# Expert blocks of a macaron layer: three PSUM banks for the up projections, downs three groups behind them

## Chip, cores and metric

The kernel runs on one core of a Trainium2 chip. The metric is the device time of the whole program in microseconds. Times within one program's executions agree to a few tenths of a per cent; the median of three runs is given.

## What is computed

The input x is 32 sequences of 256 tokens with 128 features, 8192 tokens in all. Three residual steps follow each other:

```
x = x + 0.5 * ffn(layernorm(x))
x = x + attention(layernorm(x))          # 16 heads of 8, with a Gaussian prior on the scores
x = x + 0.5 * ffn(layernorm(x))

ffn: logits = x @ gate.T + bias          # 8 FFN experts and 4 zero experts
     top 2 of the 12, softmax over the two
     h_e = silu(x @ w1[e]);  y_e = h_e @ w2[e]        # 128 -> 256 -> 128
     out = sum of w_e * y_e over the FFN experts + (weight of zero experts) * x
```

## The kernel before, in words

**Blocks and groups.** The 64 tiles of 128 tokens are cut into ten segments (`SEG`), five for each of the two ffn steps. The tokens of a segment are sorted by expert: POOL scatters their rows with indirect DMAs into a buffer `xg` in memory (L985), and after the experts it gathers the results back from `yg` (L999). The sorted rows are cut into groups of 256 slots, each of one expert. The ten segments have 15, 15, 23, 23, 23, 23, 23, 23, 19 and 11 groups, 198 in all (`G0` is the running sum). One segment's groups are one expert block. Blocks 0 and 1 run before the attention, blocks 2 to 7 between the turns of the attention over its batches (`PHASES`), blocks 8 and 9 after it. While a block runs, the next segment is routed: `plan` lists at which group step DVE does which part (norms, top 2, ranks, slots), and where PE turns and gates tokens. Blocks 4, 8 and 9, which have nothing or little to route, are the exceptions.

**One group.** Five engines pass a group on:

- SP loads two groups' rows, transposed, into `x_cols`, a ring of six groups (`load_cols`, L369). A load waits until the ups that used its place are done.
- PE computes `up` (L519 to L521, twelve matmuls in two halves) into a PSUM bank `U[n % 2]`, of which there are two, 0 and 1. It waits for the load and until the silu that read this bank is over (`hi_ready`).
- ACT computes `silu` twice from the bank, to `h_f` in fp32 (L838, a ring of three) and to `h_hi` in bf16 (L840, a ring of four). The first waits for `up_done` and for the low part of three groups earlier.
- DVE subtracts the two to `h_lo` (`low_part`, L1339, a ring of four).
- PE computes `down` (L534, L536, L537, twelve matmuls) into a bank `Y[n % 2]`, of which there are two, 2 and 3. It waits for `lo_ready` and until the y that was in the bank is copied (`y_ready`).
- ACT copies the bank to `y_rows` (`take_y`, L847, a ring of six). It waits for `down_done` and for the store that used the place.
- SP stores two groups of `y_rows` to `yg` (`store_y`, L380).

**Orders.** Each engine's order is written out by hand, and an engine that waits holds up all that stands behind the wait. At step g of a block, PE does up(g), then down(g-2), then what the plan has for routing; ACT does silu(g), then take_y(g-2); DVE does low_part(g), then its routing; SP loads group g and stores what is `AHEAD` = 9 steps behind. POOL's scatters and gathers beside a block are each released by a count of `y_ready` (`beside_block`), so that they are spread over the block.

**Around a block.** The first two ups of blocks 2 to 7 are issued in the attention turn ahead of the block, in its last step, after a count of `exp_done`. The attention uses the eight banks in its own way; `banks_left` waits at a block's step 1 until the attention's last readers are done, and `banks_back` waits after the block for its last silu and its last y. The attention puts a batch's turned columns, and its projected q and k, into bank `M[0]` = 6, read by ACT and DVE (`turn_tokens_of`, `project`, `high_part`, `low_part_of` and others); batch 0's are made in block 1, at steps 12 and 14.

Of the kernel before, what the change touches and what calls it, by code (L numbers as in the profile page):

```python
# [16 lines left out]
ALU = mybir.AluOpType  # L17
ACT = mybir.ActivationFunctionType
AX = mybir.AxisListType

P = 128


def wait(eng, sem, value):

    if not (isinstance(value, int) and value <= 0):
        eng.wait_ge(sem, value)
# [16 lines left out]
def build(nc, x, wq, bq, wk, bk, wv, bv, wo, bo, lam, gate, ebias, w1, w2, ident, tri, prior, out, reach):  # L44
# [3 lines left out]
    L = prior.shape[0]  # L48
    H, HD = 16, 8
    TILES = N // P  # L50
    NBATCH = N // L
# [10 lines left out]
    GS = 256  # L62
    groups = [(2 * n * P + FE * (GS - 1)) // GS for _, n in SEG]
# [5 lines left out]
    RX, RY = 6, 6  # L69
# [14 lines left out]
    G0 = through(groups)  # L84
# [70 lines left out]
    with ExitStack() as ctx:  # L155
# [16 lines left out]
        ident_f = sb("ident_f", [P, P])  # L172
# [87 lines left out]
        a_xn = sb("a_xn", [P, KT, D])  # L260
# [63 lines left out]
        def _(sp):  # L324
# [62 lines left out]
                sp.dma_start(out_tiles[:, t0:t0 + nt, :], xv[:, t0:t0 + nt, :]).then_inc(out_stored, 16)  # L387

            out_tiles = out.rearrange("(n p) d -> p n d", p=P)
            AHEAD = RX + 3  # L390

            def experts(q, begun=0, b=None):
                for g in range(groups[q] + AHEAD):
# [59 lines left out]
            sp.wait_ge(out_stored, 16 * (NSEG - HALF))  # L453


        U, Y, GR, TF = (0, 1), (2, 3), 4, 7
        ST, MX, PV, M = (0, 1), (2, 3, 4), 5, (6, 7)
        RK = 256

        @block.tensor  # L460
        def _(pe):
# [47 lines left out]
            def up(q, g, e):  # L509
                n = G0[q] + g  # L510
                m = E0[q] + g
                pe.wait_ge(cols_in[m // 2 % (RX // 2)], 16 * (m // RX + 1))
                wait(pe, C["hi_ready"], n - 1)
                hi, lo = (x_cols[:, m // 2 % (RX // 2), part, bass.ts(m % 2, GS)] for part in range(2))
                for c in range(2):
                    o = banks[:, U[n % 2], bass.ts(c, GS)]
                    w_hi = w_all[:, bass.ds(e + c * P, P)]
                    w_lo = w_all[:, bass.ds(e + 256 + c * P, P)]
                    pe.matmul(o, w_hi, hi, start=True, stop=False)  # L519
                    pe.matmul(o, w_hi, lo, start=False, stop=False)  # L520
                    mm = pe.matmul(o, w_lo, hi, start=False, stop=True)  # L521
                mm.then_inc(C["up_done"], 1)
# [22 lines left out]
            def experts(q, nxt=None, b=None, held=None):  # L545
                ng = groups[q]
                at = plan(nxt)
                begun = 0 if held is None else 2
                held = held or first_owners(q)
                for g in range(ng + 2):  # L550
                    if begun <= g < ng:
                        up(q, g, held[g])
                    if g == 1 and b is not None:
                        banks_left(b)
                    if g % 8 == 7 and g + 1 < ng:
                        held.update(zip(range(g + 1, g + 9), load_owners(q, g + 1)))
                    if 2 <= g < ng + 2:
                        down(q, g - 2, held.pop(g - 2))
                    for what, i in at.get(g, ()):
                        if what == "turn":  # L560
                            turn_tokens(nxt, i)
                        if what == "gate":
                            gate_logits(nxt, i)
                        if what == "ranks":
                            count_ranks(nxt)
                    if q == 1 and g == 12:
                        turn_tokens_of(0)
                    if q == 1 and g == 14:
                        project(0)
# [7 lines left out]

            def banks_back(q, nxt=None):

                pe.wait_ge(C["hi_ready"], G0[q + 1])  # L580
                pe.wait_ge(C["y_ready"], G0[q + 1])
                if nxt:
                    pe.wait_ge(R["xtf_ready"], K0[nxt + 1])
                    pe.wait_ge(R["ranks_read"], nxt + 1)
# [4 lines left out]
            def turn_tokens_of(b):  # L589

                wait(pe, A["xn_ready"], b + 1)
                wait(pe, A["kq_ready"], b)
                wait(pe, A["x_added"], b - 3)
                for t in range(KT):
                    mm = pe.transpose(banks[:, M[0], bass.ts(t, P)], a_xn[:, t, :], ident_f[:])
                mm.then_inc(A["xn_turned"], 1)

            def project(b):

                wait(pe, A["xt_ready"], b + 1)  # L600
                for which, w_hi, w_lo in ((0, wq_hi, wq_lo), (1, wk_hi, wk_lo)):
                    o = banks[:, M[0], bass.ts(which, L)]
                    pe.matmul(o, w_hi[:], a_xt_hi[:], start=True, stop=False)
                    pe.matmul(o, w_hi[:], a_xt_lo[:], start=False, stop=False)
                    mm = pe.matmul(o, w_lo[:], a_xt_hi[:], start=False, stop=True)
                mm.then_inc(A["kq_done"], 1)
# [83 lines left out]
            def turn(b, par, ahead=True, main=True, behind=True, then=None, held=None):  # L690

                nxt = 1 - par
                for s in range(8):
# [5 lines left out]
                    if raws:  # L699
                        prior_to_raws(rb, v)  # L700
                    if s == 7 and then:
                        pe.wait_ge(A["exp_done"], 16 * b + 15 + G0[then] % 2)
                        up(then, 0, held[0])
                    if s == 0:
                        if behind:
# [90 lines left out]
                turn(b, b % 2, ahead=b < NBATCH - 1, then=then, held=held)  # L796
            turn(NBATCH, 0, ahead=False, main=False)

            experts(8, 9)
            experts(9)  # L800

# [2 lines left out]
        def _(act):  # L804
# [24 lines left out]
            def by_parity(ap, slots=False):  # L829

                return ap.rearrange("p (c s j) -> p c j s" if slots else "p (c j s) -> p c j s", c=2, j=2)

            def silu(q, g):
                n = G0[q] + g
                wait(act, C["up_done"], n + 1)
                wait(act, C["lo_ready"], n - 2)
                u = by_parity(banks[:, U[n % 2], :], True)
                act.activation(by_parity(h_f[:, n % 3, :]), u, ACT.Silu)  # L838
                wait(act, C["down_done"], n - 3)
                act.activation(by_parity(h_hi[:, n % 4, :]), u, ACT.Silu).then_inc(C["hi_ready"], 1)  # L840

            def take_y(q, g):
                n = G0[q] + g
                wait(act, C["down_done"], n + 1)
                m = E0[q] + g
                wait(act, y_out[m // 2 % (RY // 2)], 16 * (m // RY))
                act.activation(y_rows[:, m % RY].rearrange("p j d -> p (j d)"), banks[:, Y[n % 2], 0:GS],  # L847
                               ACT.Copy).then_inc(C["y_ready"], 1)

            def experts(q, nxt=None, zero=()):  # L850
                ng = groups[q]
                at = plan(nxt)
                for g in range(ng + 2):
                    if g < ng:
                        silu(q, g)
                    if 4 <= g:
                        for i in zero[g - 4:g - 3]:
                            add_zero_expert(*i)
                    if 2 <= g < ng + 2:
                        take_y(q, g - 2)  # L860
                    for what, i in at.get(g, ()):
                        if what == "turn":
                            token_cols(nxt, i)
                        if what == "weigh":
                            weigh(nxt)
                    if q == 1 and g == 12:
                        token_cols_of(0)
                    if q == 1 and g == 14:
                        high_part(0)
# [10 lines left out]
            def token_cols_of(b):  # L880

                wait(act, A["xn_turned"], b + 1)
                wait(act, A["v_done"], b)
                act.activation(a_xt_hi[:], banks[:, M[0], 0:L], ACT.Copy).then_inc(A["xt_hi_ready"], 1)

            def high_part(b):

                wait(act, A["kq_done"], b + 1)
                wait(act, kq_out, 32 * b)
                for which in range(2):  # L890
                    i = act.activation(kq_hi[:, which, :], banks[:, M[0], bass.ts(which, L)], ACT.Identity,
                                       bias=bias_col[:, which:which + 1])
                i.then_inc(A["kq_hi_ready"], 1)

# [252 lines left out]
        def _(dve):  # L1147
# [252 lines left out]
            n = [0]  # L1400
# [101 lines left out]
            def token_low(b):  # L1502

                wait(dve, A["xt_hi_ready"], b + 1)
                dve.tensor_tensor(a_xt_lo[:], banks[:, M[0], 0:L], a_xt_hi[:], ALU.subtract).then_inc(A["xt_ready"], 1)

            def low_part_of(b):

                wait(dve, A["kq_hi_ready"], b + 1)
                for which in range(2):  # L1510
                    i = dve.scalar_tensor_tensor(kq_lo[:, which, :], banks[:, M[0], bass.ts(which, L)],
                                                 bias_col[:, which:which + 1], kq_hi[:, which, :], ALU.add, ALU.subtract)
                i.then_inc(A["kq_ready"], 1)

# [110 lines left out]
```

## Time and profile before

| | |
|---|---|
| median of three runs | 1262.03 us (1259.41 to 1264.59) |
| the profiled execution, own time | 1262.34 us |
| its span in the profile | 1260.4 us |
| mean granted TensorE clock | 0.908 |
| busy in the span: PE, DVE, ACT, POOL | 960.1, 909.2, 717.3, 628.9 us |
| up's matmuls L519, of 396 | 114.5 us busy, 289 ns each |
| down's matmuls L534, of 792 | 158.6 us busy, 229 ns each |
| silus L838 and L840, 198 each | 119.9 and 120.1 us busy |
| low parts L1339, 198 | 135.2 us busy, 687 ns each |
| copies of y L847, 198 | 78.2 us busy, 396 ns each |

PE is TensorE, DVE VectorE, ACT ScalarE, POOL GpSimd, and SP issues DMAs; SPq is SP's DMA issue. Matmuls overlap in PE's pipeline, so twelve records of 0.2 to 0.3 us take about 0.66 us together. In a timeline a line has the start, the duration, the engine, the line of the kernel, the operation and, in brackets, how long the engine was idle before it and what ended that, as the trace infers it. "remote" and "issue" stand for releasers that the trace doesn't name.

### The profile page before, as it was taken

The page shows a single profiled execution, that of the slowest core. Times are in us where ns is not written, and L with a number is a line of the kernel's source. Part 1 is how long each engine was busy: PE and PEld are TensorE (multiplying, and loading weights), DVE is VectorE, ACT ScalarE, POOL GpSimd, SP SyncE. Part 2 cuts the span into 40 slices and gives each one's busy share as a digit, 9 for nine tenths or more (in the row PEclk, how much of TensorE's full clock was granted, in tenths as well). Part 3 has the DMA queues.
Part 4 walks back from the last instruction along what each step waited for, and adds up shares of the span by engine and source line. Part 5 has one row for each costly group of instructions (what it writes and reads, how often), then busy time and mean ns, then how long its engine had stood idle before and what let it go on. Part 6 is the DMA issues. An engine that isn't in the chain of part 4 may idle for free.

```text
span 1260.4 us, 37278 instructions
## 1 busy us (share of the span) xinstructions
PE 960.1 (76%) x13558; PEld 635.8 (50%) x13558; DVE 909.2 (72%) x2405; ACT 717.3 (57%) x1486; POOL 628.9 (50%) x699
## 2 busy tenths in 40 slices
PE   2286678888888888887888888888888988773623
PEld 2275534475444664565446644446644556452513
DVE  6688668888888878854889688889697887432504
ACT  2174556578655776576556775557674666532413
POOL 2656645433554645455445445545544445565362
PEclk9988669999999999898999999999898999665866
DMA  8744362353221642164214621124511346153424
GB/s 245 212 112 105 100 187 59 72 120 107 56 64 50 129 123 64 49 134 131 63 52 112 151 58 53 56 55 119 149 51 52 87 80 154 60 109 78 123 58 136
DMA packets 219022, 125.26 MB, mean 99 GB/s; under 512 B 119872, under 2 KB 209069, under 8 KB 218592
## 3 DMA queue, kind: packets, MB, share of 16 engines
q1 hardware_dynamic: 202464, 93.99, 28.8%
q0 software_dynamic: 16384, 28.89, 9.1%
q8 instruction: 116, 1.90, 0.6%
q14 instruction: 58, 0.48, 0.1%
HBM read 36.25 MB, written 65.31 MB: 81 GB/s over the span
## 4 chain that ended last, share of the span: by engine, by line
PE 42%; DVE 30%; issue 14%; another core or an unknown queue 5%; ACT 5%; DMA 1%; POOL 1%; SPq 1%; DVEq 0%; POOLq 0%; ACTq 0%
DVE row_max L1478 12%; PE banks L645 8%; PE banks L674 4%; PE banks L620 3%; PE banks L537 3%; DVE h_lo L1339 3%; PE banks L534 3%; PE banks L477 3%; PE banks L521 3%; PE banks L536 3%; PE banks L519 2%; PE banks L686 2%; PE banks L520 2%; ACT probs L912 2%
## 5 line engine op out<-in xcount | busy, mean ns | idle before, releaser
L912 ACT ACTIVATE probs<-banks 128x512 f32<-128x512 f32 x512 | 278.7, 596 | 226.3 <-PE banks L645 220.6
L985 POOL DMA_INDIRECT xg<-xs,slots x256 | 259.0, 1012 | 284.0 <-PE banks L645 136.1
L999 POOL DMA_INDIRECT big<-yg,slots x256 | 254.1, 993 | 237.1 <-PE banks L645 114.7
L1478 DVE TENSOR_REDUCE row_max<-banks 128x2 f32<-128x512 f32 x512 | 329.2, 685 | 55.9 <-PE banks L645 50.4
L1339 DVE TENSOR_TENSOR h_lo<-h_f,h_hi 128x512 bf16<-128x512 f32 x198 | 135.2, 687 | 167.6 <-ACT h_hi L840 124.8
L534 PE MATMUL banks<-w_all,h_hi 128*128 x792 | 158.6, 229 | 64.5 <-issue 24.4
L674 PE MATMUL banks<-probs,v_op 128*32 128x256 f32 x2048 | 191.1, 402 | 5.4 <-ACT ot_sb L905 4.5
L838 ACT ACTIVATE h_f<-banks 128x512 f32<-128x512 f32 x198 | 119.9, 606 | 116.1 <-PE banks L521 87.0
L645 PE MATMUL banks<-band_parts,thirds 96*32 96x296 bf16 (+2 forms) x4096 | 182.2, 287 | 0.0
L620 PE MATMUL banks<-q_op,k_op 32*128 32x256 bf16 x1024 | 141.7, 285 | 43.2 <-ACT probs L912 18.3
L612 PE MATMUL banks<-k_op,q_in 32*128 32x256 bf16 x1024 | 148.9, 287 | 28.1 <-DVE row_max L1478 20.3
L519 PE MATMUL banks<-x_cols,w_all 128*128 128x256 bf16 x396 | 114.5, 289 | 56.3 <-DVE w_all L1412 19.2
L537 PE MATMUL banks<-w_all,h_lo 128*128 x792 | 153.8, 229 | 4.2 <-issue 4.2
L536 PE MATMUL banks<-w_all,h_hi 128*128 x792 | 154.3, 229 | 2.9 <-issue 2.8
L847 ACT ACTIVATE y_rows<-banks 128x256 f32<-128x256 f32 x198 | 78.2, 396 | 104.0 <-PE banks L537 53.3
L645 PEld LDWEIGHTS banks<-band_parts,thirds 96*32 96x32 bf16 x4096 | 99.6, 98 | 60.5 <-issue 60.5
L534 PEld LDWEIGHTS banks<-w_all,h_hi 128*128 128x128 bf16 x792 | 81.2, 102 | 86.7 <-issue 82.5
L840 ACT ACTIVATE h_hi<-banks 128x512 bf16<-128x512 f32 x198 | 120.1, 607 | 0.0
L521 PE MATMUL banks<-x_cols,w_all 128*128 128x256 bf16 x396 | 114.3, 289 | 4.0 <-issue 3.9
L520 PE MATMUL banks<-x_cols,w_all 128*128 128x256 bf16 x396 | 114.5, 289 | 3.0 <-issue 2.9
L620 PEld LDWEIGHTS banks<-q_op,k_op 32*128 32x128 bf16 x1024 | 48.8, 92 | 117.6 <-issue 98.0
L674 PEld LDWEIGHTS banks<-probs,v_op 128*32 128x32 f32 x2048 | 80.0, 115 | 20.0 <-issue 15.5
(173 smaller groups left out, 1655.8 us busy)
## 6 DMA issues: line engine op xcount, KB each, us to landing
yg<-y_rows SPq DMA_DIRECT2D x94, 256.0 KB
q_in<-kq_kept SPq DMA_DIRECT2D x96, 64.0 KB
k_op<-kq_kept SPq DMA_DIRECT2D x96, 64.0 KB
xg<-zeros SPq DMA_DIRECT2D x2, 2944.0 KB
xg<-xs,slots POOLq DMA_INDIRECT x256
big<-yg,slots POOLq DMA_INDIRECT x256
kq_kept<-kq_hi SPq DMA_DIRECT2D x32, 128.0 KB
kq_kept<-kq_lo SPq DMA_DIRECT2D x32, 128.0 KB
```

Source lines behind the costliest of these rows:

```text
L521: mm = pe.matmul(o, w_lo, hi, start=False, stop=True)
L534: pe.matmul(o, h_hi[:, n % 4, cols], w_hi, start=c == 0 and j == 0, stop=False, skip_group_check=True)
L536: pe.matmul(o, h_hi[:, n % 4, cols], w_lo, start=False, stop=False, skip_group_check=True)
L537: mm = pe.matmul(o, h_lo[:, n % 4, cols], w_hi, start=False, stop=c == 1, skip_group_check=True)
L620: return pe.matmul(banks[:, ST[u % 2], bass.ts(k, L)], k_op[r:r + 32, par, g, bass.ts(kt, P)], q_op[r:r + 32, g, :], start=k == 0, stop=Tr ...
L645: return pe.matmul(banks[32 * r:32 * r + 32, bank, :].rearrange("p (k c) -> p k c", k=2)[:, :, c0:c1], thirds[:], bc(band_parts[:, first:f ...
L674: mm = pe.matmul(banks[32 * j:32 * j + 32, PV, bass.ts(k, L)], v_op[:, par, kt, J * (2 * gp + k) + j, :], probs[:, w // 2 % 2, j, bass.ts( ...
L912: act.activation(probs[:, q % 2, u % 4, :], banks[:, ST[u % 2], :], ACT.Exp).then_inc(A["exp_done"], 1)
L985: pool.indirect_dma_start(xg[q], bass.IndirectOffsetOnAxis(slots[:, q % 4, c, t:t + 1], 0), xs[:, q % 2, t, :], None, bounds_check=CAP[q] ...
L999: pool.indirect_dma_start(y_back[:, i, c, :], None, yg[q], bass.IndirectOffsetOnAxis(slots[:, q % 4, c, t:t + 1], 0)).then_inc(gathered[i] ...
L1339: dve.tensor_tensor(h_lo[:, n % 4, :], h_f[:, n % 3, :], h_hi[:, n % 4, :], ALU.subtract).then_inc(C["lo_ready"], 1)
L1478: dve.tensor_reduce(row_max[:, gp, :, qt, j], banks[:, MX[(16 * b + v) % 3], :].rearrange("p (k c) -> p k c", k=2), AX.X, ALU.max).then_in ...
```

## The change

The banks of the ups are three, 0, 1 and 6, and `up_bank` numbers them; for block 9 the count goes on from block 8. An up waits for the silu three groups earlier. PE does down(g-3) in place of down(g-2) behind up(g), ACT does take_y(g-4) in place of take_y(g-2) behind silu(g), and SP's stores stand eleven steps behind the loads. The Y banks, `x_cols`, `h_f`, `h_hi`, `h_lo` and `y_rows` keep their numbers. Since bank 6 is now used by the ups, batch 0's columns in block 1 go to bank 7 (`cols_bank`), the end of block 1 waits for that batch's `kq_ready`, and block 8 waits for the last `x_added` of the attention. The first up ahead of a block no longer tells odd from even in its count of `exp_done`. In `high_part`, `low_part_of`, `token_low`, `project` and the column copies `M[0]` becomes `cols_bank(b)`, of which the two on PE are shown.

```diff
--- before.py
+++ after.py
...
@@ -387,7 +387,7 @@
                 sp.dma_start(out_tiles[:, t0:t0 + nt, :], xv[:, t0:t0 + nt, :]).then_inc(out_stored, 16)
 
             out_tiles = out.rearrange("(n p) d -> p n d", p=P)
-            AHEAD = RX + 3
+            AHEAD = RX + 5
 
             def experts(q, begun=0, b=None):
                 for g in range(groups[q] + AHEAD):
...
@@ -453,9 +453,18 @@
             sp.wait_ge(out_stored, 16 * (NSEG - HALF))
 
 
-        U, Y, GR, TF = (0, 1), (2, 3), 4, 7
+        U, Y, GR, TF = (0, 1, 6), (2, 3), 4, 7
         ST, MX, PV, M = (0, 1), (2, 3, 4), 5, (6, 7)
         RK = 256
+        BEHIND = 3
+
+        def up_bank(q, g):
+
+            return U[(g + (groups[8] if q == 9 else 0)) % 3]
+
+        def cols_bank(b):
+
+            return M[0] if b else M[1]
 
         @block.tensor
         def _(pe):
...
@@ -510,10 +519,10 @@
                 n = G0[q] + g
                 m = E0[q] + g
                 pe.wait_ge(cols_in[m // 2 % (RX // 2)], 16 * (m // RX + 1))
-                wait(pe, C["hi_ready"], n - 1)
+                wait(pe, C["hi_ready"], n - 2)
                 hi, lo = (x_cols[:, m // 2 % (RX // 2), part, bass.ts(m % 2, GS)] for part in range(2))
                 for c in range(2):
-                    o = banks[:, U[n % 2], bass.ts(c, GS)]
+                    o = banks[:, up_bank(q, g), bass.ts(c, GS)]
                     w_hi = w_all[:, bass.ds(e + c * P, P)]
                     w_lo = w_all[:, bass.ds(e + 256 + c * P, P)]
                     pe.matmul(o, w_hi, hi, start=True, stop=False)
...
@@ -547,15 +556,15 @@
                 at = plan(nxt)
                 begun = 0 if held is None else 2
                 held = held or first_owners(q)
-                for g in range(ng + 2):
+                for g in range(ng + BEHIND):
                     if begun <= g < ng:
                         up(q, g, held[g])
                     if g == 1 and b is not None:
                         banks_left(b)
                     if g % 8 == 7 and g + 1 < ng:
                         held.update(zip(range(g + 1, g + 9), load_owners(q, g + 1)))
-                    if 2 <= g < ng + 2:
-                        down(q, g - 2, held.pop(g - 2))
+                    if g >= BEHIND:
+                        down(q, g - BEHIND, held.pop(g - BEHIND))
                     for what, i in at.get(g, ()):
                         if what == "turn":
                             turn_tokens(nxt, i)
...
@@ -577,6 +586,8 @@
 
             def banks_back(q, nxt=None):
 
+                if q == 1:
+                    pe.wait_ge(A["kq_ready"], 1)
                 pe.wait_ge(C["hi_ready"], G0[q + 1])
                 pe.wait_ge(C["y_ready"], G0[q + 1])
                 if nxt:
...
@@ -592,14 +603,14 @@
                 wait(pe, A["kq_ready"], b)
                 wait(pe, A["x_added"], b - 3)
                 for t in range(KT):
-                    mm = pe.transpose(banks[:, M[0], bass.ts(t, P)], a_xn[:, t, :], ident_f[:])
+                    mm = pe.transpose(banks[:, cols_bank(b), bass.ts(t, P)], a_xn[:, t, :], ident_f[:])
                 mm.then_inc(A["xn_turned"], 1)
 
             def project(b):
 
                 wait(pe, A["xt_ready"], b + 1)
                 for which, w_hi, w_lo in ((0, wq_hi, wq_lo), (1, wk_hi, wk_lo)):
-                    o = banks[:, M[0], bass.ts(which, L)]
+                    o = banks[:, cols_bank(b), bass.ts(which, L)]
                     pe.matmul(o, w_hi[:], a_xt_hi[:], start=True, stop=False)
                     pe.matmul(o, w_hi[:], a_xt_lo[:], start=False, stop=False)
                     mm = pe.matmul(o, w_lo[:], a_xt_hi[:], start=False, stop=True)
...
@@ -699,7 +710,7 @@
                     if raws:
                         prior_to_raws(rb, v)
                     if s == 7 and then:
-                        pe.wait_ge(A["exp_done"], 16 * b + 15 + G0[then] % 2)
+                        pe.wait_ge(A["exp_done"], 16 * b + 15)
                         up(then, 0, held[0])
                     if s == 0:
                         if behind:
...
@@ -796,6 +807,7 @@
                 turn(b, b % 2, ahead=b < NBATCH - 1, then=then, held=held)
             turn(NBATCH, 0, ahead=False, main=False)
 
+            pe.wait_ge(A["x_added"], NBATCH)
             experts(8, 9)
             experts(9)
 
...
@@ -834,7 +846,7 @@
                 n = G0[q] + g
                 wait(act, C["up_done"], n + 1)
                 wait(act, C["lo_ready"], n - 2)
-                u = by_parity(banks[:, U[n % 2], :], True)
+                u = by_parity(banks[:, up_bank(q, g), :], True)
                 act.activation(by_parity(h_f[:, n % 3, :]), u, ACT.Silu)
                 wait(act, C["down_done"], n - 3)
                 act.activation(by_parity(h_hi[:, n % 4, :]), u, ACT.Silu).then_inc(C["hi_ready"], 1)
...
@@ -850,14 +862,14 @@
             def experts(q, nxt=None, zero=()):
                 ng = groups[q]
                 at = plan(nxt)
-                for g in range(ng + 2):
+                for g in range(ng + BEHIND + 1):
                     if g < ng:
                         silu(q, g)
                     if 4 <= g:
                         for i in zero[g - 4:g - 3]:
                             add_zero_expert(*i)
-                    if 2 <= g < ng + 2:
-                        take_y(q, g - 2)
+                    if g > BEHIND:
+                        take_y(q, g - BEHIND - 1)
                     for what, i in at.get(g, ()):
                         if what == "turn":
                             token_cols(nxt, i)
...
```

## Rows read from the trace of the kernel before

**Rows 1.** Windows of blocks 3 and 4, and the sum of all ten; columns above.

```profile
core 0: us, PE busy (x) PEld busy (x) DVE busy (x) ACT busy (x) POOL busy (x), PEclk, DMA share, GB/s
...
414.60:463.80 49.20, 40.86 (x491) 34.76 (x491) 38.20 (x122) 34.57 (x75) 26.45 (x25) 1.00 0.56 131
542.50:589.20 46.70, 35.95 (x426) 28.61 (x426) 17.95 (x28) 32.23 (x71) 24.37 (x26) 1.00 0.63 148
...
sum 499.90, PE 373.39 PEld 310.95 DVE 311.47 ACT 302.40 POOL 257.71; mean PE 37.34 PEld 31.10 DVE 31.15 ACT 30.24 POOL 25.77
```

**Rows 2.** The waits of PE over the whole span (us in total, times, longest).

```profile
PE banks L534 <- DVE h_lo L1339: 19.7, 26, 1.5
PE banks L534 <- ACT y_rows L847: 19.3, 11, 7.3
...
PE banks L519 <- ACT h_hi L840: 9.6, 6, 3.5
```

**Rows 3.** The timeline of PE early in block 4: start us, us, instruction.

```profile
547.38 0.27 PE L519 MATMUL banks<-x_cols,w_all 128*128 128x256 bf16 x1
...
551.36 0.27 PE L519 MATMUL banks<-x_cols,w_all 128*128 128x256 bf16 x1
```

**Rows 4.** The timeline of block 4 over one round; idle time and its releaser in brackets.

```profile
560.70 0.38 ACT L847 ACTIVATE y_rows<-banks 128x256 f32<-128x256 f32 x1 [1.21 <-PE banks L537]
...
561.49 0.23 PE L534 MATMUL banks<-w_all,h_hi 128*128 x1 [0.62 <-ACT y_rows L847]
...
561.88 0.97 POOL L985 DMA_INDIRECT xg<-xs,slots  x1 [2.08 <-ACT y_rows L847]
...
562.31 0.28 PE L519 MATMUL banks<-x_cols,w_all 128*128 128x256 bf16 x1
...
562.97 0.22 PE L534 MATMUL banks<-w_all,h_hi 128*128 x1
...
564.43 0.98 POOL L985 DMA_INDIRECT xg<-xs,slots  x1 [0.30 <-issue]
...
566.28 0.38 ACT L847 ACTIVATE y_rows<-banks 128x256 f32<-128x256 f32 x1 [1.71 <-PE banks L537]
...
567.46 0.97 POOL L985 DMA_INDIRECT xg<-xs,slots  x1 [2.05 <-ACT y_rows L847]
```

**Rows 5.** The timeline of ACT in block 4.

```profile
548.24 0.60 ACT L838 ACTIVATE h_f<-banks 128x512 f32<-128x512 f32 x1
...
560.98 0.59 ACT L838 ACTIVATE h_f<-banks 128x512 f32<-128x512 f32 x1
...
561.94 0.41 ACT L847 ACTIVATE y_rows<-banks 128x256 f32<-128x256 f32 x1
```

**Rows 6.** The timeline at the ends of blocks 4 and 9, ACT and PE.

```profile
585.39 0.65 ACT L840 ACTIVATE h_hi<-banks 128x512 bf16<-128x512 f32 x1
...
588.85 0.38 ACT L847 ACTIVATE y_rows<-banks 128x256 f32<-128x256 f32 x1 [1.83 <-PE banks L537]
...
1238.71 0.68 ACT L840 ACTIVATE h_hi<-banks 128x512 bf16<-128x512 f32 x1
1239.19 0.48 ACT L847 ACTIVATE y_rows<-banks 128x256 f32<-128x256 f32 x1
...
1240.26 0.23 PE L534 MATMUL banks<-w_all,h_hi 128*128 x1 [0.34 <-DVE h_lo L1339]
...
1241.20 0.38 ACT L847 ACTIVATE y_rows<-banks 128x256 f32<-128x256 f32 x1 [0.86 <-PE banks L537]
```

**Rows 7.** The timeline of SP's DMA queue in block 4.

```profile
560.77 1.24 SPq L369 DMA_TRANSPOSE x_cols<-xg  x1
562.05 0.57 SPq L380 DMA_DIRECT2D yg<-y_rows  x1
```

**Rows 8.** The timeline at the start of block 8, DVE and PE.

```profile
1115.23 0.42 DVE L1560 TENSOR_TENSOR x_all<-banks,x_all 128x256 f32<-128x256 f32 x1 [1.13 <-issue]
...
1116.08 0.39 PE L519 MATMUL banks<-x_cols,w_all 128*128 128x256 bf16 x1 [0.88 <-DMA x_cols<-xg]
```

More of the change, by code:

```diff
@@ L883, in token_cols_of @@
                 wait(act, A["v_done"], b)
-                act.activation(a_xt_hi[:], banks[:, M[0], 0:L], ACT.Copy).then_inc(A["xt_hi_ready"], 1)
+                act.activation(a_xt_hi[:], banks[:, cols_bank(b), 0:L], ACT.Copy).then_inc(A["xt_hi_ready"], 1)
             def high_part(b):
@@ L890, in high_part @@
                 for which in range(2):
-                    i = act.activation(kq_hi[:, which, :], banks[:, M[0], bass.ts(which, L)], ACT.Identity,
+                    i = act.activation(kq_hi[:, which, :], banks[:, cols_bank(b), bass.ts(which, L)], ACT.Identity,
                                        bias=bias_col[:, which:which + 1])
@@ L1504, in token_low @@
                 wait(dve, A["xt_hi_ready"], b + 1)
-                dve.tensor_tensor(a_xt_lo[:], banks[:, M[0], 0:L], a_xt_hi[:], ALU.subtract).then_inc(A["xt_ready"], 1)
+                dve.tensor_tensor(a_xt_lo[:], banks[:, cols_bank(b), 0:L], a_xt_hi[:], ALU.subtract).then_inc(A["xt_ready"], 1)
             def low_part_of(b):
@@ L1510, in low_part_of @@
                 for which in range(2):
-                    i = dve.scalar_tensor_tensor(kq_lo[:, which, :], banks[:, M[0], bass.ts(which, L)],
+                    i = dve.scalar_tensor_tensor(kq_lo[:, which, :], banks[:, cols_bank(b), bass.ts(which, L)],
                                                  bias_col[:, which:which + 1], kq_hi[:, which, :], ALU.add, ALU.subtract)
```

## The prediction

> **What bounds the kernel now.** Only the ten expert blocks are touched, so I read first the table of windows, with one stretch for each block [rows 1]. From the first up to the last copy of y the ten stretches sum to 499.9 us for 198 groups, about 2.5 us a group, and in them PE is busy 373.4. No engine is full throughout: in block 3, which routes the next segment, DVE is busy 38.2 of 49.2 and PE 40.9; in block 4, which routes nothing, DVE needs only 17.95 and the block still lasts 46.7. So DVE alone doesn't set the length.
>
> Next I read what PE waits for in these loops, over the whole span [rows 2]: downs wait for h_lo 19.7 us in 26 waits, ups for h_hi 9.6, downs for the copy of y 19.3. Only the first two can shrink through a third up bank and a longer way from up to down. The third can grow: there are still two Y banks.
>
> Then the timeline of block 4. Near its start nothing is late, and PE runs freely: four ups (the first half of each) start from 547.38 to 551.36, three gaps in 3.98 us, so a free pace of 1.33 us a group [rows 3]. Ten us later it doesn't [rows 4]. Three of POOL's indirect DMAs stand close together, the first from 561.88, the third from 564.43 to 565.41; an undisturbed down is copied 0.94 after its start [rows 6], but of the down that starts at 562.97 the copy starts only at 566.28, and ACT puts its 1.71 idle on that down. So PE's completions reach nobody until about 0.87 after the last of these DMAs. The next DMA itself waits for y's (2.05 idle on y_rows, start 567.46), so it goes round: the late first copies of y are at 560.70 and 566.28, 5.58 us apart, and three groups go by in one round (1.86 a group). This round, and not the number of up banks, is the pace of block 4; block 3's window has almost as many POOL instructions, 25 against 26 [rows 1], so I expect such rounds there too.
>
> **The change, part by part.** The sum is made against the profiled execution: span 1260.4, its own time 1262.34, so 1.9 lie around the span; it stands 0.3 above the median of 1262.03.
>
> *Three up banks, downs three behind.* An up now waits for the silu three before it, and a down may find its h_lo one group later. This can remove at most the 19.7 of [rows 2] and the 9.6 beside it: 29.3. What is late next is DVE itself where it routes: a wait for h_lo means that DVE is behind, and a deeper queue catches up only where DVE has slack later. Block 3 has 11 of slack in 49 [rows 1], so some of it is recovered; a round of the kind in [rows 4] takes the rest. Bounds 0 and -29.3; I take a little under a third, -9.
>
> *Copies of y four behind, with two Y banks.* This costs. ACT now copies y(n) after silu(n+4), and down(n+2) needs that bank; in PE's order it comes before up(n+6), as up(n+5), down(n+2), up(n+6) follow each other. So from up(n+4) to up(n+6) there is a chain: up to its silu 0.86 (547.38 to 548.24, [rows 3, 5]); silu to the end of the copy behind it 1.37 (560.98 to 561.94 + 0.41, [rows 5]); end of a copy to the down that it frees 0.41 (560.70 + 0.38 to 561.49, [rows 4]); that down to the next up 0.82 (561.49 to 562.31, [rows 4]). 3.46 us for two groups, 1.73 a group. Before, the same chain spans three groups, 1.15 a group, and hides under PE's 1.33. So a free stretch becomes 0.40 a group slower, while stretches held at 1.86 a group by the round are not touched. Had each block two free stretches of four groups, it would be 10 x 8 x 0.4 = 32; at the other end a late DVE or a round covers all of it, 0. As block 4 shows one such stretch and every block has rounds or routing over most of its length, I take a quarter, +8.
>
> *The end of each block.* PE's next work waits for the last y, so the tail is on the path. Before, in block 9, the last h_hi ends at 1239.39 and the last y at 1241.58: 2.2 [rows 6]. After, four y's are still to be copied when that silu is over, and two more downs wait for copies: y(n-4) 0.3 after the silu; then down(n-2) 0.41 later and 0.94 from its start to its copy (1240.26 to 1241.20); copy 0.38; and the same again for down(n). 0.28 + 2 x (0.41 + 0.94 + 0.38) = 3.74, so +1.5. In block 4 the tail is already 3.2 (586.04 to 589.23, the last y idle 1.83), and there it is +0.55 [rows 6]. Over ten blocks 5.5 to 15; +0 if the silus end earlier by as much, +20 if one more completion (about 0.9) comes late in half of the tails. I take 0.8 each, +8.
>
> *The moved queues.* SP's stores move two groups later with the copies of y, so the distance from a store to the reuse of y_rows stays three groups; a load's issue is 1.24 and a store's 0.57 [rows 7], together 1.81 for two groups of at least 2.65, so SP has room: 0. POOL's scatters and gathers are released by counts of y and so start some two groups later after the ups; they end before the block does where the last copies aren't their last release: 0, at worst two groups at 1.86 in the blocks where they run to the end, +3.7 each, which is within what I allow for tails.
>
> *Bank 6.* Batch 0's columns move to bank 7, and the wait for kq_ready behind block 1 is met by work ahead of it: 0. The new wait for the last x_added ahead of block 8: it is issued at 1115.23 and lasts 0.42; the first up starts at 1116.08, held by its own load [rows 8]. Queued behind it are all of PE's ups, but it is met 0.4 earlier: 0. The earlier exp_done wait ahead of odd blocks gains at most a fraction of a us: 0.
>
> Sum: -9 + 8 + 8 = +7, so 1262.3 + 7 = 1269.
>
> **Rivals.**
> *Faster.* Depth wins: the chain through y never binds, as DVE paces the groups, and the waits for h_lo and h_hi go. For it: these are 26 and 6 short waits [rows 2], and DVE has slack in the blocks of [rows 1]. Against it: the tail comes anyway, and the waits that are removed are the smaller part of what PE loses in a block (8.3 of block 3 is idle). -29.3 + 8 = -21 at most; with 80% recovered, -23 + 8 = -15: 1247. In the Trainium skill, Perfetto Trace Analysis, section Optimization Strategy, the same gap repeating on the engine that should be saturated can mean too few PSUM or SBUF buffers; by that rule the third bank is what these blocks lack. Here the gaps repeat with POOL's DMAs [rows 4], and the buffers that run out are Y's, which stay two.
>
> *No change.* The round and DVE set the pace everywhere, the chain is covered, and earlier silus pay for the longer tails: 1262. For it: 5.58 us for three groups whatever the banks. In this case the third bank is idle most of the time, so the change doesn't do what it says; the h_f ring of three and the ring of loads stay as they are and hold the ups at the same distance.
>
> *Much slower.* The first y of a round is copied behind a silu (1.37 in place of 0.38), so POOL is released 1.0 later in every round: at 46.7 / 5.58 = 8 rounds a block and eight blocks of that kind, 64 at most, and a third of it gives 1283. For it: the DMA at 567.46 starts 0.8 after the first late copy ends. Against it: with the counts of y moved, several DMAs may already be released. It decides only if POOL, not PE, closes the round.
>
> **How the numbers follow.** A measurement of this kernel tells about 0.5% (6.3 us) from no change. Slightly slower, the forecast (1269): 0.31; much slower (1283): 0.10, together 0.41. No change: 0.32. Faster: 0.27. The single values inside the forecast go from -29 + 0 + 0 to 0 + 32 + 20; their ends together are less likely than any one of them, so the range takes in the faster and the much slower rival and little more: 1245 to 1286.
>
> **What would show it.** Right: PE's downs waiting for y_rows clearly more than 19.3 in all; their waits for h_lo below 19.7; ups in block 4's free stretch in pairs of 3.4 to 3.5; tails of 3.7 in block 9. Wrong: waits for y_rows unchanged, blocks shorter by 1 us or more with rounds of four groups (the third bank does carry PE over a round), or tails no longer than now.

## The result and the profile after

The changed kernel takes 1274.51 us (median of 10 runs, 1267.34 to 1280.78) against 1260.09 us of the kernel before on the same chip: a ratio of 1.0121, 95% interval 1.0091 to 1.0150. It is slower by 1.2%, 14 to 15 us. The profiled execution has its own time of 1277.48 us and this span (first lines of its page: busy us, share of the span, instructions):

```profile
span 1275.5 us, 37279 instructions
...
PE 958.9 (75%) x13558; PEld 633.9 (50%) x13558; DVE 909.8 (71%) x2405; ACT 715.3 (56%) x1486; POOL 630.5 (49%) x699
```

The work is the same to within 2 us on each engine; the 15.1 us of span are waiting. The windows say where (columns as in [rows 1]; block 4, then the ten blocks together):

```profile
550.60:600.20 49.60, 38.03 (x426) 30.50 (x426) 17.93 (x28) 32.95 (x71) 24.29 (x26) 0.92 0.57 138
...
sum 511.50, PE 373.29 PEld 310.55 DVE 317.71 ACT 302.14 POOL 257.55; mean PE 37.33 PEld 31.06 DVE 31.77 ACT 30.21 POOL 25.75
```

Against [rows 1] block 4 is 2.9 us longer and the ten blocks 11.6; so about 3.5 us lie outside them, in the attention for the most part. The waits of PE answer to [rows 2] (us in total, times, longest):

```profile
PE banks L543 <- ACT y_rows L859: 42.3, 41, 5.2
...
PE banks L543 <- DVE h_lo L1351: 8.5, 11, 1.7
```

The downs' waits for h_lo fell from 19.7 to 8.5, and the ups' waits for h_hi, 9.6 before, are no longer in the list. In their place the downs wait for the copy of y 41 times in place of 11, and 42.3 us in place of 19.3. One wait was exchanged for another.

One wait of the 42.3 stands out. In block 4 PE stood 3.16 us for a copy of y, after a run of four of POOL's transfers (559.27 to 564.16):

```profile
566.61 0.28 PE L543 MATMUL banks<-w_all,h_hi 128*128 x1 [3.16 <-ACT y_rows L859]
```

Behind it the granted clock was 0.50, the lower of TensorE's two levels (1.2 in place of 2.4 GHz); the window from 568 to 572 shows it:

```profile
568.00:572.00 4.00, 4.00 (x28) 3.27 (x27) 0.76 (x2) 1.40 (x4) 1.55 (x3) 0.50 0.47 125
```

For the whole block the mean clock is 0.92 where it was 1.00, and PE is busy 38.03 us for 35.95, so up to 2.1 of block 4's 2.9 us can be slower matmuls. The ten blocks together are not longer for that reason: PE is busy 373.3 us in them, as before.

In the timeline of block 4 the loop of the prediction can be followed (start us, us, instruction; idle time in brackets). First its free stretch, where ups had started every 1.33 us [rows 3]; an up is six matmuls, three to a half (L519 to L521 have 396 records each for 198 groups), and the first of them is shown:

```profile
556.14 0.27 PE L528 MATMUL banks<-x_cols,w_all 128*128 128x256 bf16 x1
...
557.46 0.27 PE L528 MATMUL banks<-x_cols,w_all 128*128 128x256 bf16 x1
...
558.60 0.23 PE L543 MATMUL banks<-w_all,h_hi 128*128 x1 [0.32 <-ACT y_rows L859]
...
559.35 0.27 PE L528 MATMUL banks<-x_cols,w_all 128*128 128x256 bf16 x1
...
560.71 0.27 PE L528 MATMUL banks<-x_cols,w_all 128*128 128x256 bf16 x1
...
562.63 0.27 PE L528 MATMUL banks<-x_cols,w_all 128*128 128x256 bf16 x1
```

Every second gap is still 1.3, but the one between is 1.9, as a down waits there for a copy of y: 3.2 to 3.3 us for two ups, where 3.4 to 3.5 had been forecast. The same loop later in the block:

```profile
572.65 0.27 PE L528 MATMUL banks<-x_cols,w_all 128*128 128x256 bf16 x1
...
573.51 0.60 ACT L850 ACTIVATE h_f<-banks 128x512 f32<-128x512 f32 x1 [0.18 <-PE banks L530]
...
574.38 0.27 PE L528 MATMUL banks<-x_cols,w_all 128*128 128x256 bf16 x1
574.48 0.39 ACT L859 ACTIVATE y_rows<-banks 128x256 f32<-128x256 f32 x1
...
575.11 0.23 PE L543 MATMUL banks<-w_all,h_hi 128*128 x1
...
575.92 0.27 PE L528 MATMUL banks<-x_cols,w_all 128*128 128x256 bf16 x1
...
577.68 0.27 PE L528 MATMUL banks<-x_cols,w_all 128*128 128x256 bf16 x1
```

The up at 572.65 is followed by its silu at 573.51 (0.86), the copy of y behind that silu ends at 574.87 (1.36), the down that needed this bank starts at 575.11 (0.24), and the next up but one at 575.92 (0.81): 3.27 us for two groups, 1.64 a group. The prediction had 3.46; only the step from the copy to the down is shorter (0.24, not 0.41).

The end of block 9 answers to [rows 6]:

```profile
1252.86 0.59 ACT L852 ACTIVATE h_hi<-banks 128x512 bf16<-128x512 f32 x1
...
1253.97 0.23 PE L543 MATMUL banks<-w_all,h_hi 128*128 x1 [0.41 <-ACT y_rows L859]
...
1255.00 0.39 ACT L859 ACTIVATE y_rows<-banks 128x256 f32<-128x256 f32 x1 [1.00 <-PE banks L546]
1255.69 0.38 ACT L859 ACTIVATE y_rows<-banks 128x256 f32<-128x256 f32 x1 [0.30 <-PE banks L546]
1256.65 0.38 ACT L859 ACTIVATE y_rows<-banks 128x256 f32<-128x256 f32 x1 [0.57 <-PE banks L546]
```

From the end of the last h_hi (1253.45) to the end of the last y (1257.03) it takes 3.6 us, 2.2 before; 3.74 had been worked out. In block 4 the tail grew more, from 3.2 to 5.7 (594.47 to 600.18), not by 0.55:

```profile
593.88 0.59 ACT L852 ACTIVATE h_hi<-banks 128x512 bf16<-128x512 f32 x1
...
595.54 0.98 POOL L997 DMA_INDIRECT xg<-xs,slots  x1 [0.63 <-ACT y_rows L859]
595.95 0.38 ACT L859 ACTIVATE y_rows<-banks 128x256 f32<-128x256 f32 x1 [0.92 <-PE banks L546]
596.83 0.98 POOL L997 DMA_INDIRECT xg<-xs,slots  x1 [0.30 <-issue]
598.11 0.97 POOL L997 DMA_INDIRECT xg<-xs,slots  x1 [0.30 <-issue]
598.30 0.38 ACT L859 ACTIVATE y_rows<-banks 128x256 f32<-128x256 f32 x1 [1.98 <-PE banks L546]
599.48 0.97 POOL L997 DMA_INDIRECT xg<-xs,slots  x1 [0.40 <-issue]
599.80 0.38 ACT L859 ACTIVATE y_rows<-banks 128x256 f32<-128x256 f32 x1 [1.11 <-remote]
```

Behind the last silu there are five copies, three before, and the last three follow idle times of 0.9, 2.0 and 1.1 us, beside POOL's transfers at gaps of 0.3 to 0.4. Such transfers stood in this tail before the change too (585.87 to 589.40, the last y idle 1.83); what is new is that more trips of a down and a copy run beside them. The longest tail is block 1's, 9.20 us for 3.45. There ACT stands for 4.23 us ahead of `kq_hi`, behind which its last copies wait, while four transfers run (143.06 to 147.74):

```profile
148.88 0.84 ACT L903 ACTIVATE kq_hi<-banks,bias_col 128x256 bf16<-128x256 f32 x2 [4.23 <-remote]
```

For the whole I divide each block at the start of its last up, from the timelines: from the first up to the last up (ups), and from there to the end of the last y (behind). The rest is the span less the blocks.

| profile | ups | behind | rest | ratio to the kernel before |
|---|---|---|---|---|
| before | 436.4 | 63.4 | 760.6 | |
| after | 435.3 | 75.8 | 764.4 | 1.0121 |

### The profile page after: what moved, and what is told of

Read it like the earlier page. It is cut to its first block, busy times and chain, and to the rows that moved or that the text cites. A ratio compares the mean times of both kernels' runs of the same rounds, so it can differ in the third digit from the quotient of the medians.

```text
span 1275.5 us, 37279 instructions
## 1 busy us (share of the span) xinstructions
PE 958.9 (75%) x13558; PEld 633.9 (50%) x13558; DVE 909.8 (71%) x2405; ACT 715.3 (56%) x1486; POOL 630.5 (49%) x699
## 4 chain that ended last, share of the span: by engine, by line
PE 40%; DVE 26%; issue 14%; ACT 8%; another core or an unknown queue 7%; DMA 2%; POOL 1%; SPq 1%; DVEq 0%; ACTq 0%; POOLq 0%
DVE row_max L1490 12%; PE banks L656 7%; PE banks L685 4%; PE banks L543 3%; PE banks L631 3%; ACT h_hi L852 3%; PE banks L530 3%; PE banks L697 3%; PE banks L545 3%; PE banks L546 2%; ACT probs L924 2%; PE banks L528 2%; PE banks L486 2%; PE banks L529 2%
## 5 line engine op out<-in xcount | busy, mean ns | idle before, releaser
L543 PE MATMUL banks<-w_all,h_hi 128*128 x792 | 161.1, 231 | 99.5 <-issue 48.3
L545 PE MATMUL banks<-w_all,h_hi 128*128 x792 | 155.9, 231 | 0.1
```

The costliest lines, as they stand in the source:

```text
L543: pe.matmul(o, h_hi[:, n % 4, cols], w_hi, start=c == 0 and j == 0, stop=False, skip_group_check=True)
L545: pe.matmul(o, h_hi[:, n % 4, cols], w_lo, start=False, stop=False, skip_group_check=True)
```

## The experiments

Each is compared with the kernel before on its own chip. The median of that kernel was 1260 with the changed kernel and 1271, 1259, 1269 and 1270 us in the four sets of runs below (e1 to e4, e5 to e8, e9 to e11, e12), so ratios are compared, and times of different sets are not. "ups", "behind" and "rest" are of one profile each.

Theory 1: with two Y banks, copies of y four behind make a chain of two groups through y, and a longer tail. Rival: something else in the change (the third bank, the moved bank, the waits, the deeper queue, POOL's later release).

**e1, the third up bank alone.**

```diff
-            AHEAD = RX + 5
+            AHEAD = RX + 3
-        BEHIND = 3
+        BEHIND = 2
-                for g in range(ng + BEHIND + 1):
+                for g in range(ng + 2):
-                    if g > BEHIND:
-                        take_y(q, g - BEHIND - 1)
+                    if g >= 2:
+                        take_y(q, g - 2)
```

> The changed kernel with downs two groups and copies of y two groups behind, as before the change; the third up bank, the bank of batch 0's columns and the new waits stay. Theory 1 (the copies of y four behind, with two Y banks, make a chain of two groups and a longer tail): all of the loss goes, 1256 to 1264 where the kernel before has 1260; tails and free stretches as before. Rival (the third bank, the moved bank of batch 0 or the new waits cost the time): stays at 1268 or more.

Ratio 1.0008 (0.9976 to 1.0041). The loss is gone, and nothing is gained. The bank, the moved columns and the new waits cost nothing that can be measured, and a third up bank by itself buys nothing: the downs' waits for h_lo stay.

```profile
PE banks L543 <- DVE h_lo L1351: 23.9, 29, 1.5
...
PE banks L543 <- ACT y_rows L859: 15.7, 11, 7.3
```

**e2, copies three behind.**

```diff
-                for g in range(ng + BEHIND + 1):
+                for g in range(ng + 3):
-                    if g > BEHIND:
-                        take_y(q, g - BEHIND - 1)
+                    if g >= 3:
+                        take_y(q, g - 3)
```

> Downs three behind, copies of y three behind in place of four. Theory 1: the chain through y then spans three groups, 1.15 a group, and hides; the tail is shorter by one trip of a copy and a down (1.7); most of the loss goes: 1258 to 1266. Rival (downs three behind cost the time themselves): stays at 1270 or more.

Ratio 0.9976 (0.9944 to 1.0009): one step of ACT's order takes the whole loss away. Downs three behind are no burden. The waits of PE (h_lo 4.6, y_rows less than half of the changed kernel's):

```profile
PE banks L543 <- ACT y_rows L859: 18.9, 22, 2.0
...
PE banks L543 <- DVE h_lo L1351: 4.6, 6, 1.4
```

**e3, the third bank given to y.** Downs three and copies four behind, two up banks, three Y banks.

```diff
-        U, Y, GR, TF = (0, 1, 6), (2, 3), 4, 7
+        U, Y, GR, TF = (0, 1, 6), (2, 3, 1), 4, 7
-            return U[(g + (groups[8] if q == 9 else 0)) % 3]
+            if q in (0, 1, 8, 9):
+                return (0, 6)[(G0[q] + g) % 2]
+            return g if g < 2 else (6, 0)[g % 2]
+
+        def y_bank(q, g):
+
+            return Y[(g + (groups[8] if q == 9 else 0)) % 3]
-                wait(pe, C["hi_ready"], n - 2)
+                wait(pe, C["hi_ready"], n - 1)
-                wait(pe, C["y_ready"], n - 1)
+                wait(pe, C["y_ready"], n - 2)
```

(`down` and `take_y` take their bank from `y_bank(q, g)`.)

> Downs three and copies four behind, as in the changed kernel, but the third bank goes to y (three Y banks, two up banks). Theory 1: the chain through y spans three groups and hides, and in the tail no down waits for a copy: 1252 to 1263, tails of 2.2 to 3.5. Rival (POOL, released by counts of y that come two groups later, costs the time): stays at 1270 or more, with rounds as long as in the changed kernel.

Ratio 1.0017 (0.9985 to 1.0050). With the order of the changed kernel and another Y bank the loss is gone, so the order hurts through the Y banks. As POOL is released by the same counts as in the changed kernel, its later release doesn't make that loss. The tails did not all fall to 3.5: those of blocks 0, 1 and 6 are above 7 us. In this profile ups and behind are 497.8 us, 13.3 less than in the changed kernel; its rest is long, 779.2, and is taken up under e9.

**e4 and e5, the chain without the deeper downs.** e4 has downs two and copies three behind; e5 has the same order with e3's banks.

```diff
-        BEHIND = 3
+        BEHIND = 2
-                for g in range(ng + BEHIND + 1):
+                for g in range(ng + 3):
-                    if g > BEHIND:
-                        take_y(q, g - BEHIND - 1)
+                    if g >= 3:
+                        take_y(q, g - 3)
```

> Downs two behind, copies of y three behind. Here y(n) is copied behind silu(n+3) and down(n+2) stands ahead of up(n+5): again a chain of two groups. Theory 1: ups go in pairs of 3.4 to 3.5 us in free stretches and the loss stays, 1267 to 1276. Rival (the deeper queue between up and down, or the fourth copy in hand, is the cause): 1258 to 1264.

> The order of e4 (downs two, copies three behind) with the third bank given to y in place of up. The chain from a silu through a copy to the down that it frees then spans three groups. Theory 1 (the chain makes e4's loss): most of e4's 2.2% goes, ratio 0.995 to 1.006. Rival (ACT's order alone, which puts a silu ahead of each copy, makes it): ratio 1.015 or more.

e4: 1.0216 (1.0165 to 1.0268), worse than the changed kernel, beyond what theory 1 gave. e5: 1.0028 (0.9996 to 1.0060). The same orders on PE and ACT, with one Y bank more and one up bank fewer, give back 1.9%. What the downs wait for in e4, then in e5:

```profile
PE banks L543 <- ACT y_rows L859: 63.2, 45, 19.9
...
PE banks L543 <- DVE h_lo L1351: 26.3, 17, 11.5
```

```profile
PE banks L549 <- DVE h_lo L1357: 21.1, 25, 2.2
...
PE banks L549 <- ACT y_rows L865: 6.0, 9, 1.7
```

Two of e4's waits are not the chain: 19.9 for y in block 8 and 11.5 for h_lo in block 9 stand beside long runs of POOL's gathers at gaps of 0.3 us. The changed kernel has such holds too (16.43 at 1168.71 and 19.87 at 1240.23), but there the trace puts them down to "issue", so they are not in its 42.3. Without them e4 has 43.3 for y and 14.8 for h_lo. The wait for y is what goes in e5; the wait for h_lo stays, as the downs are two behind in both. e2 and e4 both copy three behind and have two Y banks; they differ in how far the downs are behind. What sets the runs apart is how many groups lie on the way from an up through y to a later up: with two (the changed kernel, e4, e6, e7) the ratios of this document are 1.0075 to 1.0216, with three or more (the others) 0.9963 to 1.0068. Why e4 costs 0.9% more than the changed kernel, with the same loop, is not shown; it also lacks the deeper downs.

**e6, POOL released earlier.** The changed kernel with counts of y two lower, so that POOL's transfers stand to the ups as before the change.

```diff
-                    rows(q, t, t + 1, (C[done], G0[block] + after[0], G0[block] + after[1]))
+                    lead = 2 if done == "y_ready" else 0
+                    rows(q, t, t + 1, (C[done], *(G0[block] + max(1, a - lead) for a in after)))
```

> The changed kernel, with POOL's scatters and gathers beside a block released by counts of y that are two lower (not below the block's first). Theory 2 (part of the loss is POOL: its transfers now begin two groups later and run into the block's tail, where they hold back completions): ratio 1.003 to 1.009 where the changed kernel has 1.012, tails of blocks 4 to 7 shorter by 1 to 2 us each. Rival (the tail's trips through y alone): ratio 1.010 to 1.014.

Ratio 1.0214 (1.0182 to 1.0245), 0.9% above the changed kernel. Theory 2's gain does not come: earlier is worse. The edit did not take the transfers out of the tails, though: in block 4 they stand there up to 603.01, and the tail is 5.75 us, 5.71 in the changed kernel. So whether transfers in the tail cost time is not tested. POOL's timeline in block 4 (e6, then the changed kernel) suggests why earlier is worse: a first run of seven transfers (from 560.00 to the seventh at 567.93) in place of four (559.27 to 563.18), and the next one 12.5 us behind the run's start in place of 7.9.

```profile
560.00 1.02 POOL L997 DMA_INDIRECT xg<-xs,slots  x1 [6.13 <-ACT y_rows L859]
...
567.93 0.98 POOL L997 DMA_INDIRECT xg<-xs,slots  x1 [0.47 <-issue]
572.47 0.97 POOL L997 DMA_INDIRECT xg<-xs,slots  x1 [3.57 <-ACT y_rows L859]
```

```profile
559.27 1.02 POOL L997 DMA_INDIRECT xg<-xs,slots  x1 [6.14 <-ACT y_rows L859]
...
563.18 0.98 POOL L997 DMA_INDIRECT xg<-xs,slots  x1 [0.30 <-issue]
567.15 0.97 POOL L997 DMA_INDIRECT xg<-xs,slots  x1 [3.00 <-ACT y_rows L859]
```

**e7, catching up at the end.** The changed kernel, with two copies of y behind each of the last two silus.

```diff
-                    if g > BEHIND:
-                        take_y(q, g - BEHIND - 1)
+                    due = [g - BEHIND - 1] if g > BEHIND else []
+                    if g >= ng - 2:
+                        due = {ng - 2: [ng - 6, ng - 5], ng - 1: [ng - 4, ng - 3], ng: [ng - 2], ng + 1: [ng - 1]}.get(g, [])
+                    for i in due:
+                        take_y(q, i)
```

> The changed kernel, with two copies of y behind each of a block's last two silus, so that only two copies are left behind the last one, as before the change. Theory 1a (the loss sits in the tails): 8 to 12 us go, ratio 1.002 to 1.006, tails of 2.2 to 3.5. Rival 1b (it sits in the chain, all along the block): ratio 1.009 to 1.013.

Ratio 1.0075 (1.0051 to 1.0099), between the two expectations: about 0.5% comes back. It doesn't settle the share of the tails. In block 9 the tail is 2.5 us (from the end of the last h_hi, 1247.11, to 1249.64; 3.6 without the edit), as meant:

```profile
1246.52 0.59 ACT L852 ACTIVATE h_hi<-banks 128x512 bf16<-128x512 f32 x1
...
1248.57 0.38 ACT L859 ACTIVATE y_rows<-banks 128x256 f32<-128x256 f32 x1 [0.50 <-PE banks L546]
1249.26 0.38 ACT L859 ACTIVATE y_rows<-banks 128x256 f32<-128x256 f32 x1 [0.30 <-PE banks L546]
```

But blocks 4 to 7 keep tails of 5.2 to 5.9, and over all blocks the time behind the last up is 75.3 as against 75.8; what came back in this profile lies in the ups (429.4 against 435.3).

**e8 and e12, two more with three Y banks.** e8 is e3 with e6's edit, e12 is e3 with e7's.

> e3 (third bank to y, downs three and copies four behind) with POOL released two counts earlier. Theory 2: e3's tails, still long beside a short stretch of ups, shorten; ratio 0.990 to 0.998, faster than the kernel before. Rival: as e3, 1.000 to 1.005.

> Downs three and copies four behind as in the changed kernel, the third bank given to y (as in e3), and two copies behind each of a block's last two silus (as in e7). If chain and tail are two separate costs, this takes both away: ratio 0.992 to 0.999, below e3's 1.002 and e7's 1.0075. If they are one and the same cost, it stays at e3's 1.000 to 1.005.

e8: 1.0068 (1.0039 to 1.0096), no gain; it lies above e3, but the intervals overlap, so that earlier release costs here too is likely and not shown. e12: 1.0015 (0.9988 to 1.0043), the same as e3 (1.0017). Where the third Y bank has taken the chain away, catching up brings nothing more: so what e7 gives back is probably no separate cost beside the chain through y.

**e9 and e10, POOL released later.** Theory 3, formed after e6: long runs of transfers cost, and later counts break them. e9 is the kernel before with counts of y two higher (below), e10 is e2 with counts one higher.

```diff
-                    rows(q, t, t + 1, (C[done], G0[block] + after[0], G0[block] + after[1]))
+                    late = 2 if done == "y_ready" else 0
+                    rows(q, t, t + 1, (C[done], *(G0[block] + min(groups[block], a + late) for a in after)))
```

> The kernel before, with POOL's scatters and gathers beside a block released by counts of y that are two higher (at most the block's last). Theory 3 (what costs is long unbroken runs of POOL's transfers, as completions wait for a run's end; later counts break the runs, earlier ones join them, as e6 showed): longest runs in blocks 3 to 7 shorter by 1 to 3 transfers, ratio 0.990 to 0.998. Rival (the transfers now run into the tails and the attention behind): ratio 1.000 to 1.008.

> e2 (third up bank, downs and copies of y three behind) with POOL's counts one higher. Theory 3: ratio 0.990 to 0.996, below e2's 0.998 and the kernel before. Rival: as e2 or above it, 0.996 to 1.004, with tails longer than e2's.

e9: 1.0032 (1.0007 to 1.0058); e10: 1.0035 (1.0010 to 1.0060). Theory 3 falls as a way to gain: later is worse too. The windows of the ten blocks and the spans of e9, then of e11 below, which ran on the same chip, suggest where it went:

```profile
core 0 of [0], span 1274.0 us
...
sum 489.20, PE 370.38 PEld 310.46 DVE 311.08 ACT 302.50 POOL 239.87; mean PE 37.04 PEld 31.05 DVE 31.11 ACT 30.25 POOL 23.99
```

```profile
core 0 of [0], span 1261.3 us
...
sum 491.80, PE 369.99 PEld 311.49 DVE 315.11 ACT 301.43 POOL 255.47; mean PE 37.00 PEld 31.15 DVE 31.51 ACT 30.14 POOL 25.55
```

e9's blocks are the shorter ones and hold 15.6 us less of POOL's work, and yet its span is 12.7 longer: outside the blocks it takes 784.8 us, e11 769.5. The transfers that left the blocks lie in the attention. Over the profiles the seven stretches between blocks 1 and 8 grow with the number of POOL's instructions in them: 668 us with 385 (e8), 674 with 394 (before), 691 with 405 (e3, whose long rest this is), 698 with 415 (e9). But their mean granted clock falls in the same order, 0.94, 0.93, 0.92 and 0.91, and no run separates the two.

**e11, three Y banks and copies three behind.** Downs three behind, e3's banks, e2's order on ACT.

> Downs three and copies three behind, with the third bank given to y (two up banks, three Y banks). Theory 1: no chain through y is shorter than four groups, and no tail waits for a copy; if Y banks were what runs out while POOL holds completions back, ratio 0.985 to 0.995. Rival (the groups are held by POOL and DVE, whatever the banks): 0.996 to 1.003.

Ratio 0.9963 (0.9930 to 0.9996): just faster than the kernel before, the best of all, and not to be told from e2 (0.9976). That lies outside theory 1's range and in the rival's (0.996 to 1.003), so Y banks were not what ran out most of the time. With two up banks the ups wait for h_hi again, 16.3 us in 12 waits; in e2 no such wait is listed. The order of e2 and e11 without any third bank was not run.

| profile | ups | behind | rest | ratio |
|---|---|---|---|---|
| e1: downs 2, copies 2, three up banks | 440.8 | 65.9 | 760.7 | 1.0008 |
| e2: downs 3, copies 3, three up banks | 421.7 | 74.8 | 764.2 | 0.9976 |
| e4: downs 2, copies 3, three up banks | 455.8 | 69.0 | 771.6 | 1.0216 |
| e5: downs 2, copies 3, three Y banks | 427.5 | 65.2 | 767.4 | 1.0028 |
| e3: downs 3, copies 4, three Y banks | 422.3 | 75.5 | 779.2 | 1.0017 |
| e11: downs 3, copies 3, three Y banks | 423.4 | 67.4 | 770.5 | 0.9963 |

## Why the prediction came out as it did

The forecast was +7 us to 1269, slower; measured are 1.2%, 14 to 15 us, to 1274.5. Side and range hold, and the mechanism named for it, two Y banks with copies four behind, is the one that e2 to e5 show. The sizes were off: by the tables the three terms miss by about 6, 6 and 4 us, nearly as much each as their sum, so that the side came out right is in part luck. The tables give these steps (us, differences of single profiles, e2's from a set whose kernel before took 1271, and so good to a few us each):

| step | ups | behind | rest |
|---|---|---|---|
| before to e2: third up bank, downs and copies three behind | -14.7 | +11.4 | +3.6 |
| e2 to the changed kernel: copies four behind | +13.6 | +1.0 | +0.2 |

- *Deeper queue, -9.* Too small for the ups: -15. The waits it was to shorten nearly go: of 19.7 for h_lo and 9.6 for h_hi, e2 has 4.6 left, where the prediction took a third. It is the downs three behind that earn it, not the third bank (23.9 for h_lo in e1). But the same step adds 11 us behind the last up, where three downs in place of two are left, and e2's ratio leaves only about 3 us of gain (7 to -1).
- *Chain through y, +8.* Too small: +14 in the ups, and 1.45% between the ratios of e2 and the changed kernel. The loop itself was worked out well (3.27 us against 3.46 for two groups), but not its reach: a quarter of two free stretches a block was allowed, 32 us as the upper end. In block 4 it holds the free stretch, and it is met again from 572.65 on, far from it: the rounds of threes of [rows 4] are gone there, and POOL's transfers come in ones and twos. That stretches held by the rounds are not touched was wrong. The fall of the clock in block 4 was not foreseen.
- *Tails, +8.* +12 behind the last up, but 11 of them are in e2 already, which is not slower. So most of it is no price of the copies four behind: it belongs to the deeper downs, and is in part only moved, as the last up comes earlier. Block 9 came as worked out (3.6 for 3.74); blocks 4 to 7 have 5.7 to 6.2 for 3.2 to 3.8. For block 4 the prediction had only +0.55, as if the late completion in the old tail covered the new trips; they are late as well. Whether POOL's later release has a part in it is open.
- *Bank 6, the moved columns, the waits: 0.* Right within e1's interval. *SP and POOL's moved release: 0.* e3, which keeps both, is not clearly slower than the kernel before (1.0017, 0.9985 to 1.0050); whether its long rest hides a cost of POOL's release is open.

Open is where the 4 us of the rest come from: e2 has them (764.2), e1 has not (760.7).

The rival "faster" falls with the waits for y that took the place of those for h_lo. The rule of the Trainium skill, Perfetto Trace Analysis, section Optimization Strategy, that consistent bubbles can mean too few buffers, held in the changed kernel's order for another buffer than the change added: Y, not up (e3 against the changed kernel). In the kernel before, the third up bank alone bought nothing (e1). "No change" falls with the interval. "Much slower", by POOL released too late, falls as a mechanism with e3. Left open is why earlier and later releases are both worse: runs of transfers and transfers in the attention are seen in the profiles, but no run here separates them.

## What to carry to other kernels

When a consumer's copy is put further behind, count the groups on the whole loop, from the producer through the copy back to the next producer, against the number of buffers it passes. Moving the copies by one more group than the downs, with two buffers, turned a hidden loop of three groups into a binding one of two, and cost more than the deeper queue earned. Put a spare bank where the loop is shortest, and look at the order first: with downs and copies both three behind, two Y banks (e2) did as well, within the noise, as three (e11).

## What was not expected of the hardware

PE's completions come late while POOL's indirect transfers stand close together. In the tail of the changed kernel's block 4 the last two y's came after 1.98 and 1.11 us of idle time, beside transfers 0.3 to 0.4 us apart. In its block 9 it is far more: an up's last matmul ends at 1220.36, while gathers run at gaps of 0.3 us until 1238.58, and its silu starts 17.9 us later:

```profile
1238.25 0.60 ACT L850 ACTIVATE h_f<-banks 128x512 f32<-128x512 f32 x1 [21.55 <-remote]
```

And the moment at which such transfers are released matters, up to a per cent and in both directions: counts two lower cost 0.9% on the changed kernel (1.0121 to 1.0214), two higher 0.3% on the kernel before.
